# Another order of one step over all engines: embedding and projections first, the gate later, the choice of experts a step later, the ranks behind the carry

## The diff under test

On TensorE the embedding (of group v) and the projections (of u) come right after the turning of u's tokens, and the turning of h2 (of w) follows behind the counts; the gate moves from before the scores to behind them, just ahead of the outer products, and the ranks from behind the outer products to behind the carry. The gate's result moves from a bank of score_ps to free columns of qkv_ps, and its copy on VectorE waits for the outer products to end. On VectorE the choice of experts is made one step later (of z), ahead of the masks; the member table comes after the first state, the gate's copy after that, and the second state ahead of the attention sum. On ScalarE the squares come first, then the embedding's copy, then the copies of q, k and v, and the three features in a row. The embedded tokens get two buffers.

```diff
@@ -151,7 +151,7 @@
...
-        embed_T = sb("embed_T", [P, 2 * CHUNK])
+        embed_T = [sb(f"embed_T{s}", [P, 2 * CHUNK]) for s in range(2)]
         minus_half = sb("minus_half", [P, TILES])
@@ -239,7 +239,7 @@
...
         RANK = slice(0, TILES * NB)
-        GATE, H = slice(0, TILES * (EXPERTS + 1)), slice(0, TILES * C)
+        GATE, H = slice(2 * CHUNK, 2 * CHUNK + TILES * (EXPERTS + 1)), slice(0, TILES * C)
@@ -559,10 +559,10 @@
...
                 act.wait_ge(embed_ready, v.count(1))
-                if v.back(1).exists:
-
-                    act.wait_ge(kv_ready, v.back(1).count(1))
-                sc.activation(embed_T[:, :], front_ps[:, 0, EMBED], ACT.Identity, bias=embed_bias[:, 0:1])\
+                if v.back(2).exists:
+
+                    act.wait_ge(kv_ready, v.back(2).count(1))
+                sc.activation(embed_T[two(v)][:, :], front_ps[:, 0, EMBED], ACT.Identity, bias=embed_bias[:, 0:1])\
                     .then_inc(embed_done, 1)
@@ -629,21 +629,20 @@
             def step(t):
                 f, v, u, a, w, z, y = stages(t)
                 if w.exists:
-                    copy_h2(w)
                     square_h2(w)
+                if v.exists:
+                    copy_embed(v)
                 if u.exists:
                     copy_qkv(u)
+                if w.exists:
+                    copy_h2(w)
+                if f.exists:
+                    for n in range(3):
+                        features(f, n)
                 if z.exists:
                     gap_tanh(z)
-                if f.exists:
-                    features(f, 0)
-                if v.exists:
-                    copy_embed(v)
                 if a.exists:
                     copy_heads(a)
-                if f.exists:
-                    features(f, 1)
-                    features(f, 2)
 
             groups(step)
 
@@ -789,12 +788,15 @@
...
-            def gate_spread(w):
+            def gate_spread(w, u):
                 mean = gate_sb[:, :, EXPERTS]
+
                 dve.wait_ge(gate_ready, w.count(1))
+                if u.exists:
+                    dve.wait_ge(mid_ready, u.count(1))
                 if w.back(1).exists:
                     dve.wait_ge(gate_step, w.back(1).count(GATED, 2))
-                ve.tensor_copy(gate_sb[:, :, :], score_ps[:, 2, GATE].rearrange("p (b k) -> p b k", b=TILES))\
+                ve.tensor_copy(gate_sb[:, :, :], qkv_ps[:, 0, GATE].rearrange("p (b k) -> p b k", b=TILES))\
                     .then_inc(spread_step, 1)
@@ -856,23 +858,22 @@
                 f, v, u, a, w, z, y = stages(t)
                 if u.exists:
                     deviations(u)
-                if w.exists:
-                    gate_spread(w)
-                if u.exists:
                     decay_qk(u)
                 if z.exists:
-                    find_member(z)
+                    gate_experts(z)
                 if a.exists:
                     for r in range(4):
                         mask_scores(a, r)
-                if w.exists:
-                    gate_experts(w)
                 if u.exists:
                     own_heads(u, 0)
+                if z.exists:
+                    find_member(z)
+                if w.exists:
+                    gate_spread(w, u)
+                if u.exists:
+                    own_heads(u, 1)
                 if a.exists:
                     add_attention(a)
-                if u.exists:
-                    own_heads(u, 1)
                 if z.exists:
                     place(z)
 
@@ -973,10 +974,10 @@
...
-            def turn_h2(w, u):
+            def turn_h2(w, v):
                 pe.wait_ge(h2_done, w.count(1))
-                if u.exists:
-                    pe.wait_ge(embed_done, u.count(1))
+                if v.exists:
+                    pe.wait_ge(embed_done, v.count(1))
                 for b in range(TILES):
@@ -986,23 +987,23 @@
...
                     pe.wait_ge(state_done, u.back(1).count(1))
+                if u.back(3).exists:
+                    pe.wait_ge(spread_step, u.back(3).count(SPREAD, 1))
                 for j in range(2):
                     part = slice(C * j, C * (j + 1))
-                    te.matmul(qkv_ps[:, j, 0:2 * CHUNK], wqk_c[part, :], embed_T[part, :], start=True, stop=True)
+                    te.matmul(qkv_ps[:, j, 0:2 * CHUNK], wqk_c[part, :], embed_T[two(u)][part, :], start=True, stop=True)
                 for i in range(2):
...
                         part, at = slice(C * j, C * (j + 1)), 2 * CHUNK + P * i
-                        last = te.matmul(qkv_ps[:, j, at:at + P], embed_T[part, CHUNK * i:CHUNK * (i + 1)],
+                        last = te.matmul(qkv_ps[:, j, at:at + P], embed_T[two(u)][part, CHUNK * i:CHUNK * (i + 1)],
                                          wkv_c[part, :], start=True, stop=True)
...
-            def scores(a, w, u):
+            def scores(a, u):
                 pe.wait_ge(heads_loaded[two(a)], a.nth(2, 4 * 16))
...
                     pe.wait_ge(h2_done, a.back(1).count(1))
-                if w.exists:
-                    pe.wait_ge(spread_step, w.count(SPREAD, 1))
                 if u.exists:
@@ -1018,11 +1019,14 @@
...
-            def gate(w):
+            def gate(w, u):
                 pe.wait_ge(h2_copied, w.count(1))
+                if u.exists:
+                    pe.wait_ge(v_done, u.count(2))
+                    pe.wait_ge(q_dec_done, u.count(2))
                 for q in range(2):
-                    at = 2 * (EXPERTS + 1) * q
-                    last = te.matmul(score_ps[:, 2, at:at + 2 * (EXPERTS + 1)], h2_T[:, CHUNK * q:CHUNK * (q + 1)],
+                    at = GATE.start + 2 * (EXPERTS + 1) * q
+                    last = te.matmul(qkv_ps[:, 0, at:at + 2 * (EXPERTS + 1)], h2_T[:, CHUNK * q:CHUNK * (q + 1)],
                                      wg_c[:, :, :].rearrange("p i e -> p (i e)"), start=True, stop=True)
@@ -1058,10 +1062,10 @@
...
-            def embedding(v, w):
+            def embedding(v):
                 pe.wait_ge(feat_done, v.count(3))
-                if w.exists:
-                    pe.wait_ge(h2_copied, w.count(1))
+                if v.back(4).exists:
+                    pe.wait_ge(h2_copied, v.back(4).count(1))
                 for n in range(2):
@@ -1125,26 +1129,26 @@
                 f, v, u, a, w, z, y = stages(t)
                 if u.exists:
                     turn_h(u)
-                if w.exists:
-                    turn_h2(w, u)
+                if v.exists:
+                    embedding(v)
+                if u.exists:
+                    project_in(u)
                 if y.exists:
                     count_group(y)
-                if u.exists:
-                    project_in(u)
                 if w.exists:
-                    gate(w)
-                if v.exists:
-                    embedding(v, w)
+                    turn_h2(w, v)
                 if a.exists:
-                    scores(a, w, u)
+                    scores(a, u)
+                if w.exists:
+                    gate(w, u)
                 if u.exists:
                     outer(u)
-                if z.exists:
-                    rank(z)
                 if a.exists:
                     heads(a)
                 if u.exists:
                     carry(u)
+                if z.exists:
+                    rank(z)
                 if a.exists:
                     project(a)
```

More of the change, by code:

```diff
@@ L1033, in turn_h @@
                 for i in range(2):
-                    last = te.transpose(score_ps[:, 3, P * i:P * (i + 1)], embed_T[:, CHUNK * i:CHUNK * (i + 1)],
+                    last = te.transpose(score_ps[:, 3, P * i:P * (i + 1)], embed_T[two(u)][:, CHUNK * i:CHUNK * (i + 1)],
                                         ident[:, :])
```

## What the kernel has to compute

```python
# embedding: silu of x and three sigmoids of x (one per basis), each through a linear layer
h = silu(x) @ W_base.T + b_base + sigmoid(x * bases) @ W_spline.T + b_spline
# attention on layernorm(h): 8 heads of 8, chunks of 128 tokens, a state S carried along the image
scores = (q @ k.T) * mask                        # inside the chunk, with decay
out    = scores @ v + (q * q_dec) @ S
S      = blk * S + (k * k_dec).T @ v
h = h + out @ w_proj + b_proj
# experts on layernorm(h): the best 2 of 8 by a gate, each 64 -> 256 -> 64 with gelu
top_w, top_i = top_k(xf @ Wg + bg, 2);  top_w = softmax(top_w)
h = h + sum over the two experts of top_w * (gelu(xf @ W1[e] + b1[e]) @ W2[e] + b2[e])
```

## Where the time went without the edit

| | before |
|---|---|
| time, median of 3 | 1462.41 us (1461.87 to 1469.58) |
| the profiled execution: its time, its span | 1469.83 us, 1467.6 us |
| busy share of the span: PE, PEld, DVE, ACT, POOL | 84%, 59%, 57%, 47%, 58% |
| chain that ended last: PE, issue, DVE, POOL | 63%, 12%, 12%, 7% |
| mean granted TensorE clock | 0.914 of full |

### Profiler output for the unedited kernel

The page is one execution under the profiler, slowest core; times in us unless marked ns, Lnnn a source line. Parts: engine busy times, 40 slices in busy tenths (PEclk is TensorE's granted clock), DMA queues, the critical chain, the costliest instruction groups (busy, mean ns, idle before and its releaser), DMA issues.

```text
span 1467.6 us, 61905 instructions
## 1 busy us (share of the span) xinstructions
PE 1234.6 (84%) x24796; PEld 860.9 (59%) x24796; DVE 841.0 (57%) x3768; ACT 683.4 (47%) x1911; POOL 856.0 (58%) x1222
## 2 busy tenths in 40 slices
PE   3888888889899988888988996079999999999994
PEld 2676666777677766666776775044444444444442
DVE  2777667776767655677677775134444444444442
ACT  3444434443434433444444431056666666666662
POOL 1255455555546544555555565237777777777777
PEclk9999899988979877899999986589999999999997
DMA  3222122222212211122222211354443434444430
GB/s 68 48 59 51 47 51 58 54 52 52 58 41 59 53 44 41 50 55 52 57 52 56 55 42 25 119 158 123 130 124 105 128 115 129 121 124 124 123 97 0
DMA packets 100014, 110.06 MB, mean 75 GB/s; under 512 B 21952, under 2 KB 71783, under 8 KB 99728
## 3 DMA queue, kind: packets, MB, share of 16 engines
q1 hardware_dynamic: 79760, 88.45, 22.3%
q0 software_dynamic: 19968, 17.66, 4.6%
HBM read 67.48 MB, written 25.39 MB: 63 GB/s over the span
## 4 chain that ended last, share of the span: by engine, by line
PE 63%; issue 12%; DVE 12%; POOL 7%; SPq 3%; ACT 2%; DMA 1%; POOLq 0%; DVEq 0%
PE score_ps L1015 10%; PE score_ps L1176 8%; PE qkv_ps L1188 7%; POOL out L532 7%; PE score_ps L1111 5%; PE front_ps L1067 4%; DVE probs L766 4%; PE qkv_ps L1051 3%; PE qkv_ps L1057 3%; DVE sent L788 3%; PE front_ps L982 3%; PE qkv_ps L991 3%; PE score_ps L1025 2%; PE score_ps L1119 2%; PE front_ps L1198 2%
## 5 line engine op out<-in xcount | busy, mean ns | idle before, releaser
L532 POOL DMA_INDIRECT out<-result,rows x368 | 373.7, 1015 | 160.9 <-issue 108.5
L505 POOL DMA_INDIRECT scratch<-sent,dest x256 | 258.9, 1011 | 73.4 <-issue 63.8
L662 ACT ACTIVATE hidden<-score_ps,weights 128x512 f32<-128x512 f32 x368 | 223.0, 689 | 68.2 <-PE score_ps L1176 68.2
L490 POOL TENSOR_TENSOR rstd<-var,minus_half 128x4 f32<-128x4 f32 x64 | 66.6, 1040 | 307.4 <-DVE var L737 307.4
L1176 PE MATMUL score_ps<-x_T,weights 64*128 64x256 f32 x1472 | 185.5, 392 | 44.3 <-ACT x_T L655 44.3
L766 DVE TENSOR_TENSOR probs<-score_ps,decay_mask 128x512 f32<-128x512 f32 x256 | 159.3, 684 | 108.5 <-PE score_ps L1015 103.6
L932 DVE TENSOR_TENSOR weighted<-front_ps,rows 128x512 f32<-128x512 f32 x92 | 63.6, 692 | 230.4 <-PE front_ps L1198 230.4
L595 ACT ACTIVATE heads_T<-score_ps 128x256 f32<-128x256 f32 x64 | 24.6, 384 | 365.5 <-PE score_ps L1111 365.5
L1176 PEld LDWEIGHTS score_ps<-x_T,weights 64*128 64x128 f32 x1472 | 135.7, 188 | 78.9 <-ACT x_T L655 66.3
L1188 PE MATMUL qkv_ps<-hidden,weights 128*64 128x512 f32 x736 | 178.2, 605 | 0.0
L1111 PE MATMUL score_ps<-probs,v_pad 64*32 64x64 f32 x8192 | 128.8, 261 | 13.6 <-issue 12.6
(11 more groups left out here) (150 smaller groups left out, 2338.6 us busy)
## 6 DMA issues: line engine op xcount, KB each, us to landing
weights<-in_bucket_weights SPq DMA_DIRECT2D x92, 388.0 KB, 3.2
xin<-in_x SPq DMA_DIRECT2D x128, 128.0 KB, 2.8
qk_heads<-qk_T SPq DMA_DIRECT2D x256, 64.0 KB
rows<-scratch SPq DMA_DIRECT2D x92, 140.0 KB, 2.1
out<-result,rows POOLq DMA_INDIRECT x368
scratch<-sent,dest POOLq DMA_INDIRECT x256
scratch<-padding_sb SPq DMA_DIRECT2D x29, 140.0 KB, 2.0
padding_sb<-in_padding SPq DMA_DIRECT2D x1, 140.0 KB, 2.3
```

Of the source, the lines that this page charges most:

```text
L490: gp.tensor_tensor(rstd[two(u)][:, :], var[:, :], minus_half[:, :], ALU.pow).then_inc(rstd_done, 1)
L505: gp.indirect_dma_start(out=scratch[:, :], out_offset=bass.IndirectOffsetOnAxis(ap=dest[two(y)][:, b:b + 1], axis=0), in_=sent[y.slot][:, ...
L532: gp.indirect_dma_start(out=out.rearrange("b t c -> (b t) c"), out_offset=bass.IndirectOffsetOnAxis(ap=ids, axis=0), in_=result[two(k)][:, ...
L662: sc.activation(hidden[two(k)][n][:, :].rearrange("p (q i t) -> p i q t", q=2, i=2), up_ps[:, 2 * (n // 2):2 * (n // 2) + 2, 2 * P * (n % ...
```

## A guess before measuring

TensorE was taken to set the pace of the 64-group stage, near 14 us per step. 63 us of removed waits less 20 us given back made 43, taken as 38 us: 1424 us, 8 times in 10 between 1396 and 1450.

## Timing with the edit

Run time went up by 1.0%.

| | before | changed |
|---|---|---|
| time, median of 4 | 1462.14 us (1461.17 to 1469.58) | 1480.05 us (1477.37 to 1483.44) |
| ratio to before, 95% interval | | 1.0101 (1.0054 to 1.0148) |
| span of the profiled execution | 1467.6 us | 1475.5 us |
| mean granted TensorE clock over the span | 0.914 | 0.848 |

The changed kernel is 1.0% slower; the ratios in this document are taken over the fast runs of both kernels and need not equal the quotient of the medians. The profiled execution of before (1469.83 us) was longer than all four of the table, that of the changed kernel (1477.37 us) is its shortest, so the traces show 8 of the 18 us between the medians.

The account below looks back on a forecast made before the run.

Parts of the forecast that it names:

- The waits that would go: TensorE, group stage: the turning's wait for the attention sum and the carry's for the middle state, 0.98 us per step.
- Waits counted as time: TensorE, group stage: 0.98 us of removed waiting per step taken as time saved, about 63 us over 64 groups.
- a clock that "may gain a little": TensorE's clock: may gain a little, but the stretches under "issue", 12% of the chain of waits, stay.
- The sum: Group stage: 63 us removed less 20 us given back is 43, lowered to 38 us for waits not fully hidden.
- The heads' wait of 0 to 0.5 us per step for the masks: TensorE's heads, as VectorE reaches the masks later: wait 0 to 0.5 us, say 0.3, 20 us given back.
- The way to slower: VectorE's chain, experts ahead of masks, becomes the cycle; heads wait 1.2 us per step, clock falls: 1475 us; slower 0.08.

## Afterwards

### Why the prediction was wrong

The forecast was 1424 us, 2.6% faster; measured were 1480.05 us, 1.0% slower.

The main cause: TensorE ran at half clock for about twice as long. In the 800 us from 100 to 900, with 58 groups in both kernels, the mean granted clock fell from 0.89 to 0.79, and TensorE's busy time for nearly the same products rose from 706.4 to 744.6 us. That is as much as its idle time fell, so the step stayed at 13.75 us. Slower filling and draining account for the 8 us between the two profiled executions; the medians lie 18 us apart, and where the other 10 us arise no trace shows. With only the embedding, the projections, the counts and the turning put back in their old order (and ScalarE's copies to match) the clock was 0.88 and the kernel took 1438.74 us, a ratio of 0.9778 (0.9734 to 0.9821) to the kernel before.

- **The waits that would go: right.** The turning of h2 no longer waited for the attention sum (42.1 us to 0.0 in the 800), nor the carry for the middle state (16.0 us to 0.0). The forecast was 0.98 us per step; 58.1 us over 58 steps is 1.0.
- **Waits counted as time, with a clock that "may gain a little": the step that failed.** The sum took TensorE's durations from the kernel before and let only the gaps between them shrink. But the new order put the small products side by side: turning, scores, gate. Behind them the clock fell, 53 times in the 800 us against 29, each of the 53 within 2.0 to 5.3 us of the start of a step's scores. The dense outer products, which came next, paid for it: a group takes 1.97 us at clock 0.50 and 1.11 us at 1.00 in both kernels, and of 58 groups 30 ran wholly at 0.50, where before it was 10.
- **What the runs say of the fall.** Widening the gate's products from 18 to 126 columns, with nothing else moved, lifted the clock to 0.87 and brought the time to 1471.88 us, level with before (ratio 0.9991, 0.9956 to 1.0026). Moving the gate alone, from the scores to behind the heads, brought back half of the clock (0.84) and no time (1484.88 us, ratio 1.0103). Two dense, useless products ahead of the scores, 41 us of work in the 800, raised the clock to 0.85 and cost no time that shows against the change (ratio 1.0035 against 1.0101); the same products at the end of a step raised it to 0.83, at 1.2% more time. Taking away TensorE's wait for the copy of h2 ahead of the gate left the clock at 0.78 and the time at 1480.48 us. So that wait is not what takes the clock down: the order of the same products does, and wider or added dense products bring most or part of it back. Two things stay open: how much belongs to the missing embedding and how much to the gate, and whether added dense work must stand beside the scores. The two places of it differ by 0.02 in the clock, and the 1.2% of time are about the 18 us of waiting ahead of the gate that it fills in the one place and not in the other.
- **The heads' wait of 0 to 0.5 us per step for the masks: right in kind, hidden at first.** In the changed kernel it was only 5.7 us of the 800, likely because a slow TensorE comes late. Where the clock recovered it came out: 36.2 us, 0.63 us per step, with the gate behind the heads; 15.6 us with the wide gate. It is one of the waits that kept these two kernels from getting below the kernel before. That the choice of experts, now ahead of the masks, is what makes it is likely but was not tested.
- **What was not in the sum.** The gate's wait for ScalarE's copy of h2 (13.9 us) was new, but taking it away gained nothing clear of the noise (ratio 1.0055 against 1.0101), as the heads then waited longer. Filling and draining of the pipeline cost 4 us each in the profiled runs. In the sum's favour, a step's scores take 1.59 us at full clock in place of 1.82, for a reason that is not shown. The clock is not all of the miss either: with the wide gate, at 0.87, TensorE was still idle for 84.8 us of the 800, and the kernel came level with before and not near 1424 us.
- **The way to slower.** It was named as VectorE's chain becoming the cycle "while the clock falls more often", with 1475 us. The time was near by luck, the mechanism only half right: the clock fell with hardly any wait for VectorE (5.7 us at the heads, where 1.2 us per step had been named).

The Trainium skill, page "TensorE: Matmul & The Clock Gate", section "What's actually happening", says that the clock is set "based on how busy the PE has been recently", and gives it two states, half and full. The two levels agree with the trace (1.00 and 0.50). If busy means the time that the engine is at work, the trace does not agree with the first: the busy share went up from 88% to 93% while the clock went down.

### What to carry to other kernels

Where TensorE sets the pace, read the granted clock of the stretch beside its idle time before and after a reordering: a gap that is closed is worth nothing if the clock falls for it. The fastest kernel here idled more than the slow one it was made from (77.0 us against 49.6 in the 750 us from 100 to 850), at a clock of 0.90 against 0.79. Where thin products (few rows, few columns) end up in a line ahead of heavy work, look whether the clock falls behind them; in this kernel, wider products or dense work in the step brought most or part of it back (0.87 and 0.83 to 0.85, from 0.79). And try the parts of a reordering one by one: here the moves of the embedding, the projections, the counts and the turning cost 3.3% (1.0101 / 0.9778 by the ratios to the kernel before) and hid that the others gain 2.2%.

### What the runs showed of the hardware

- More work can make a kernel faster: with seven times the gate's columns the ratio was 0.9991 against 1.0101. And 41.3 us of dense products nobody reads cost nothing that shows when placed ahead of the scores (1.0035), where they ran in place of 18.8 us of waiting and at a clock of 0.85 instead of 0.79.
- The granted clock can stay at 0.50 through 5.00 us in which TensorE is busy without a gap (194 to 199 us of the changed kernel).
- At a given level of the clock a group of outer products took the same time in both kernels, 1.11 us at 1.00 and 1.97 us at 0.50; only how many groups ran at which level changed.
